# Rounding by VectorE's integer outputs, and back to floats on ScalarE, in a feed-forward block with a piecewise-linear GELU

**Profile.** How to read it: one execution, slowest core, us unless ns; L and a number is a source line. 1 busy time by engine, 2 the same in 40 slices (tenths; PEclk the granted TensorE clock), 3 DMA queues, 4 the chain that set the end, 5 groups by cost and what they waited for, 6 DMA issues and landing times.

```text
span 387.7 us, 4998 instructions
## 1 busy us (share of the span) xinstructions
PE 367.8 (95%) x1744; PEld 278.0 (72%) x1744; DVE 330.9 (85%) x627; ACT 211.1 (54%) x342; POOL 35.5 (9%) x35
## 2 busy tenths in 40 slices
PE   0989999999999999999999999999999999999994
PEld 0556454555688978658888988875789988987883
DVE  0169999999999999999769999999765756999997
ACT  3203665473526299584243489845144159859850
POOL 5210600000120040001002010001001100010000
PEclk9999999999999999999999999999999999999998
DMA  4590200030000020000010000000000000000002
GB/s 121 184 423 21 55 0 0 2 109 1 2 0 0 2 54 3 0 1 2 0 56 1 0 2 0 2 2 0 20 35 0 2 0 2 1 2 1 0 2 109
DMA packets 4393, 11.77 MB, mean 30 GB/s; under 512 B 1040, under 2 KB 1424, under 8 KB 3984
## 3 DMA queue, kind: packets, MB, share of 16 engines
q1 hardware_dynamic: 3600, 9.34, 6.3%
q0 software_dynamic: 768, 2.11, 2.0%
HBM read 9.35 MB, written 2.10 MB: 30 GB/s over the span
## 4 chain that ended last, share of the span: by engine, by line
PE 71%; issue 12%; DVE 11%; POOL 2%; ACT 2%; DMA 1%; POOLq 0%; DVEq 0%; ACTq 0%
PE pf L1880 17%; PE pa L1873 10%; PE pf L2077 7%; PE pa L1880 7%; PE pf L1873 5%; PE pa L1992 5%; PE pf L2057 4%; PE pa L2077 3%; PE pa L1923 2%; PE pf L1992 2%; PE pa L1886 2%; PE pa L1965 1%; PE pf L2006 1%; PE pf L1886 1%; DVE conv L1046 1%
## 5 line engine op out<-in xcount | busy, mean ns | idle before, releaser
L2077 PE MATMUL pf<-wf,ring 128*128 128x256 f32 x192 | 43.8, 379 | 0.0
L2077 PEld LDWEIGHTS pf<-wf,ring 128*128 128x128 f32 x192 | 36.1, 190 | 5.5 <-issue 0.5
L556 ACT ACTIVATE sact<-pf 128x512 f32<-128x512 f32 (+1 forms) x18 | 10.8, 598 | 28.9 <-PE pf L1880 28.7
L2057 PE MATMUL pf<-w_hi,ring_r 128*128 128x256 f32 x132 | 24.5, 282 | 0.0
L580 ACT ACTIVATE ring_i<-pf,b 128x512 int32<-128x512 f32 x24 | 16.3, 685 | 10.9 <-PE pf L1880 4.8
L2057 PE MATMUL pf<-w_lo,ring_r 128*128 128x256 f32 x72 | 20.5, 289 | 1.0 <-DVE ring_r L1194 1.0
L1880 PE MATMUL pf<-fx_hi,wup_lo 128*128 128x512 f32 x66 | 21.2, 402 | 0.0
L2057 PEld LDWEIGHTS pf<-w_hi,ring_r 128*128 128x128 f32 x132 | 20.7, 189 | 0.0
L1880 PE MATMUL pf<-fx_hi,wup_hi 128*128 128x512 f32 x66 | 20.7, 394 | 0.0
L1880 PE MATMUL pf<-fx_lo,wup_hi 128*128 128x512 f32 x66 | 20.7, 394 | 0.0
L413 POOL TENSOR_TENSOR msz<-msz,vecs 128x4 f32<-128x4 f32 x4 | 5.6, 1404 | 157.1 <-ACT msz L539 157.1
(11 more groups left out here) (299 smaller groups left out, 966.3 us busy)
## 6 DMA issues: line engine op xcount, KB each, us to landing
out<-resid SPq DMA_DIRECT2D x8, 256.0 KB, 2.0
wup_lo_raw<-w_up SPq DMA_DIRECT2D x1, 1408.0 KB, 8.1
wf_lo_raw<-w_f SPq DMA_DIRECT2D x1, 1024.0 KB, 11.6
wf<-w_f SPq DMA_DIRECT2D x1, 1024.0 KB, 4.7
wqkv_lo_raw<-w_qkv SPq DMA_DIRECT2D x1, 768.0 KB, 4.1
w_lo_raw<-w SPq DMA_DIRECT2D x1, 768.0 KB, 9.6
wmix<-w_mix SPq DMA_DIRECT2D x1, 512.0 KB, 5.2
wexp_lo_raw<-w_exp SPq DMA_DIRECT2D x1, 256.0 KB, 3.0
```

The lines of the kernel that those rows point to most:

```text
L2057: mm = nc.tensor.matmul(ps[:, c0:c0 + D], x[:, j, cols], w[:, j, :], start=False, stop=(j == UP - 1 and p == 1), skip_group_check=True)
L2077: mm = nc.tensor.matmul(FPS[c][t // 2][:, (t % 2) * D:(t % 2 + 1) * D], F[c].hq[:, g % 4, t * P:(t + 1) * P], wf2[:, g, :], start=(g == 0 ...
```

**Old kernel.**

- time, median of 3 runs: 388.55 us (388.24 to 389.44)
- profiled execution: 389.54 us, span 387.7 us
- TensorE (PE) busy: 367.8 us, 95%
- VectorE (DVE) busy: 330.9 us, 85%
- ScalarE (ACT) busy: 211.1 us, 54%

**Task.**

```python
def float2fix(x, mantissa_bits):
    s = jnp.float32(2.0 ** mantissa_bits)
    q = jnp.round(x * s) / s
    return x + jax.lax.stop_gradient(q - x)

def pwlin_gelu_basic(x, mantissa_bits_in, mantissa_bits_out):
    xq = float2fix(x, mantissa_bits_in)
    y = jnp.interp(xq, _PWL_X, _PWL_Y)
    y = jnp.where(xq > 4.0, xq, jnp.where(xq < -4.0, jnp.float32(0.0), y))
    return float2fix(y, mantissa_bits_out)
```

**Change tried.** Two roundings leave VectorE's own instructions. The interpolation multiplies by 256 and writes its sum as int32 into the tile of the left GELU values; a new ScalarE instruction per group, `hidden_out`, turns it into a float scaled by 1/256; `round_hidden` goes. At a chunk's end the bias (times 256, made once by `bias_256`) is added into an int32 tile, and the sum with the residual scales it back; `final_round` goes. The waits follow the new owners of the tiles. All engines' programs are in a new order (about half of the diff's lines); below is the order of ScalarE, VectorE and TensorE near the end, cut.

```diff
             def gelu_left(c, g):
                 act.wait_ge(seg_ok, KF * c + g + 1)
                 if g >= 2:
-                    act.wait_ge(yq_ok, KF * c + g - 1)
+                    act.wait_ge(hq_ok, KF * c + g - 1)
...
+            def hidden_out(c, g):
+                act.wait_ge(yq_ok, KF * c + g + 1)
+                if g >= 4:
+                    act.wait_ge(ff_ps, KF * c + g - 3)
+                nc.scalar.activation(F[c].hq[:, g % 4, :], F[c].yq[:, g % 2, :], ACT.Copy, scale=1.0 / 256.0).then_inc(hq_ok, 1)
...
             def rise_by_distance(c, g):
-                nc.vector.tensor_tensor(F[c].dx[:, g % 2, :], F[c].dx[:, g % 2, :], F[c].gr[:, g % 2, :], ALU.mult).then_inc(dxg_ok, 1)
+                nc.vector.scalar_tensor_tensor(F[c].dx[:, g % 2, :], F[c].dx[:, g % 2, :], -1.0 / SEG, F[c].gr[:, g % 2, :],
+                                               ALU.mult, ALU.mult).then_inc(dxg_ok, 1)
 
             def interpolate(c, g):
-                nc.vector.scalar_tensor_tensor(F[c].dx[:, g % 2, :], F[c].dx[:, g % 2, :], -1.0 / (256.0 * SEG), F[c].gl[:, g % 2, :],
+                nc.vector.scalar_tensor_tensor(F[c].yq[:, g % 2, :], F[c].gl[:, g % 2, :], 256.0, F[c].dx[:, g % 2, :],
                                                ALU.mult, ALU.add).then_inc(yq_ok, 1)
-
-            def round_hidden(c, g):
-                dve.wait_ge(yq_ok, KF * c + g + 1)
-                if g >= 4:
-                    dve.wait_ge(ff_ps, KF * c + g - 3)
-                nc.vector.tensor_scalar(F[c].hq[:, g % 4, :], F[c].dx[:, g % 2, :], ROUND_256, ROUND_256, ALU.add, ALU.subtract
-                                        ).then_inc(hq_ok, 1)
...
-                nc.vector.tensor_tensor(fin[:, cut].rearrange("p (t n) -> p t n", n=D), FPS[c][i][:, :].rearrange("p (t n) -> p t n", n=D),
-                                        b2_sb[:, :].unsqueeze(1).broadcast_to([P, 2, D]), ALU.add).then_inc(fin_ok, 1)
-
-            def final_round(c, i):
-                fin = F[c].fin
+                nc.vector.scalar_tensor_tensor(fin[:, cut].rearrange("p (t n) -> p t n", n=D),
+                                               FPS[c][i][:, :].rearrange("p (t n) -> p t n", n=D), 256.0,
+                                               b2_256[:, :].unsqueeze(1).broadcast_to([P, 2, D]), ALU.mult, ALU.add).then_inc(fin_ok, 1)
...
-                nc.vector.tensor_tensor(H[c][:, cut], fin[:, cut], H[c][:, cut], ALU.add).then_inc(fino_ok, 1)
+                nc.vector.scalar_tensor_tensor(H[c][:, cut], F[c].fin[:, cut], 1.0 / 256.0, H[c][:, cut], ALU.mult, ALU.add
+                                               ).then_inc(fino_ok, 1)
...
+            act3_split(3, 2)
+            act3_split(3, 3)
+            up_silu(3, 4)
+            up_silu(3, 5)
+            act3_split(3, 4)
+            act3_split(3, 5)
             segment_number(2, 0)
             quantised(2, 0)
-            segment_number(2, 1)
             gelu_left(2, 0)
             gelu_right(2, 0)
...
-            up_silu(3, 4)
-            up_silu(3, 5)
-            act3_split(3, 3)
-            act3_split(3, 4)
-            act3_split(3, 5)
...
             act3_split(3, 3)
             act3_split(3, 4)
             act3_split(3, 5)
+            distance(2, 0)
+            gelu_rise(2, 0)
+            rise_by_distance(2, 0)
...
+            up(3, 2)
+            up(3, 3)
             n_in(2, 0)
             n_in(2, 1)
-            up(3, 2)
-            up(3, 3)
+            up(3, 4)
+            up(3, 5)
             hidden(2, 0)
+            z_in(3, 0)
             hidden(2, 1)
-            up(3, 4)
+            down(3, 0)
```

More of the change, by code:

```diff
@@ L633, in _ @@
             norm_in(1, 1)
+            local_out(0, 0)
+            local_out(0, 1)
             keys_in(1, 0)
@@ L710, in _ @@
             act.wait_ge(b1s_ok, 2)
             quantised(0, 0)
+            segment_number(0, 0)
+            gelu_left(0, 0)
+            gelu_right(0, 0)
             segment_number(0, 1)
             quantised(0, 1)
-            values_in(2, 1)
-            gelu_left(0, 0)
-            gelu_right(0, 0)
+            quantised(0, 2)
+            gelu_left(0, 1)
+            gelu_right(0, 1)
             segment_number(0, 2)
             z_square(1, 0)
-            quantised(0, 2)
+            local_out(2, 0)
@@ L720, in _ @@
+            hidden_out(0, 0)
+            segment_number(0, 3)
             widen(2)
[L721 to L724, removed]
+            quantised(0, 3)
             local_out(2, 1)
+            gelu_left(0, 2)
+            gelu_right(0, 2)
+            quantised(0, 4)
+            segment_number(0, 4)
+            hidden_out(0, 1)
             gate_tanh(2, 0)
-            quantised(0, 3)
-            gelu_left(0, 2)
@@ L729, in _ @@
             gate_tanh(2, 1)
-            gelu_right(0, 2)
+            quantised(0, 5)
             gelu_left(0, 3)
             gelu_right(0, 3)
-            segment_number(0, 4)
-            quantised(0, 4)
+            z_square(1, 1)
+            segment_number(0, 5)
+            hidden_out(0, 2)
+            gelu_left(0, 4)
+            quantised(0, 6)
             attn_out(2, 0)
+            hidden_out(0, 3)
             attn_out(2, 1)
-            gelu_left(0, 4)
             gelu_right(0, 4)
-            z_square(1, 1)
@@ L759, in _ @@
             domain_rows(3)
+            token_in(3, 0)
+            token_in(3, 1)
             up_silu(1, 0)
@@ L801, in _ @@
             segment_number(1, 2)
+            quantised(1, 2)
+            quantised(1, 3)
             segment_number(1, 3)
-            quantised(1, 3)
+            hidden_out(1, 0)
             gelu_left(1, 2)
-            local_out(3, 0)
             gelu_right(1, 2)
+            hidden_out(1, 1)
+            gelu_left(1, 3)
             segment_number(1, 4)
-            local_out(3, 1)
-            gelu_left(1, 3)
-            gelu_right(1, 3)
             quantised(1, 4)
             widen(3)
+            hidden_out(1, 2)
+            gelu_right(1, 3)
             gelu_left(1, 4)
@@ L815, in _ @@
             segment_number(1, 5)
+            local_out(3, 0)
+            local_out(3, 1)
             gelu_right(1, 4)
+            segment_number(1, 6)
+            quantised(1, 6)
             z_square(2, 0)
             z_square(2, 1)
-            segment_number(1, 6)
-            quantised(1, 6)
+            gate_tanh(3, 0)
+            hidden_out(1, 3)
             gelu_left(1, 5)
             gelu_right(1, 5)
-            gate_tanh(3, 0)
-            gelu_left(1, 6)
+            z_mean(2)
             gate_tanh(3, 1)
-            gelu_right(1, 6)
+            hidden_out(1, 4)
             segment_number(1, 7)
             quantised(1, 7)
-            z_mean(2)
             attn_out(3, 0)
+            gelu_left(1, 6)
+            hidden_out(1, 5)
+            gelu_right(1, 6)
+            gelu_left(1, 7)
             attn_out(3, 1)
-            gelu_left(1, 7)
             gelu_right(1, 7)
-            mix_tanh(3, 0)
             z_split(2, 0)
             z_split(2, 1)
+            mix_tanh(3, 0)
+            hidden_out(1, 6)
+            hidden_out(1, 7)
             up_silu(2, 0)
+            up_silu(2, 1)
             mix_tanh(3, 1)
-            up_silu(2, 1)
             up_silu(2, 2)
             act3_split(2, 0)
+            up_silu(2, 3)
             act3_split(2, 1)
+            z_square(3, 0)
             act3_split(2, 2)
-            z_square(3, 0)
-            up_silu(2, 3)
             act3_split(2, 3)
+            up_silu(2, 4)
             z_square(3, 1)
-            up_silu(2, 4)
             up_silu(2, 5)
@@ L904, in _ @@
             quantised(3, 0)
+            segment_number(3, 1)
             gelu_left(3, 0)
+            quantised(3, 1)
             gelu_right(3, 0)
-            quantised(3, 1)
-            segment_number(3, 1)
-            segment_number(3, 2)
             gelu_left(3, 1)
             gelu_right(3, 1)
+            hidden_out(2, 6)
+            hidden_out(2, 7)
             quantised(3, 2)
+            segment_number(3, 2)
+            segment_number(3, 3)
+            hidden_out(3, 0)
+            quantised(3, 3)
+            hidden_out(3, 1)
             gelu_left(3, 2)
             gelu_right(3, 2)
-            segment_number(3, 3)
-            quantised(3, 3)
-            quantised(3, 4)
             gelu_left(3, 3)
             gelu_right(3, 3)
+            quantised(3, 4)
             segment_number(3, 4)
+            segment_number(3, 5)
+            hidden_out(3, 2)
+            quantised(3, 5)
             gelu_left(3, 4)
+            hidden_out(3, 3)
             gelu_right(3, 4)
[L923 to L926, removed]
             gelu_left(3, 5)
             gelu_right(3, 5)
+            segment_number(3, 6)
+            quantised(3, 6)
+            hidden_out(3, 4)
+            segment_number(3, 7)
             gelu_left(3, 6)
             gelu_right(3, 6)
+            hidden_out(3, 5)
             quantised(3, 7)
```

(220 more changed lines are left out.)

422 lines of the change are left out of this document (179 added, 243 removed).

**Estimate beforehand.** TensorE was taken to bound the kernel until about 340 us, VectorE the last stage, with ScalarE taking over after the change. 388.6 - 1 - 4.2 - 0.9 + 1.8 gave about 384.3 us, range 378.5 to 389.5 us.

**Effect.** The kernel now needs 0.64% less time.

| | before | after |
|---|---|---|
| time, median of 5 runs each, same chip | 388.44 us | 386.57 us |
| ratio, with its 95% interval | 1 | 0.9936 (0.9921 to 0.9951) |
| profiled execution, span | 387.7 us | 384.8 us |
| VectorE busy, ScalarE busy | 330.9, 211.1 us | 317.7, 225.2 us |

The account below looks back on a forecast made before the run.

Parts of the forecast that it names:

- the largest term: Last stage: some 12 hidden-group roundings leave VectorE's path, 0.35 us each, 4.2 us saved.
- the 1.8 us taken back for ScalarE: Last stage: about 1.5 us lost as ScalarE takes over the pace, some 0.3 us by the last group's slower conversion.
- The step that failed: GELU groups of chunks 2 and 3: VectorE, busy 22.00 of 22 us, sets the pace; TensorE waits for rounded groups.
- The step on the result roundings: Very end: the last two result roundings on VectorE, 0.43 us each, stand alone; removing them saves 0.9 us.
- the 1 us for the roundings of chunks 0 and 1: Hidden groups of chunks 0 and 1: roundings lie mostly under TensorE's work; removing them saves 1 us.
- ScalarE does fill up: Last stage: 17.99 us plus 8 conversions of 0.55 us makes 22.4 us on ScalarE, against about 19 on VectorE.
- the opposite forecast of 392 us: Last 16 groups: ScalarE stalls for VectorE's sums, 0.3 us more per group, about 392 us; chance of slower 0.16.
- The 1.5 us given back for ScalarE's pace: Last stage: ScalarE, filled by conversions, takes over the pace and gives back about 1.5 us of the gain.
- The switches between the two functions: Chunks 2 and 3: chunk 3's SiLU all passes before chunk 2's GELUs, saving function switches; no size given.

Follow-up runs that it names:

- the two twins: Changed kernel with half the columns of ScalarE's conversions, or of VectorE's GELU differences, left out in ten last-stage groups; ratios 0.9931 and 0.9921 of before.

**Why the prediction was right about the direction and wrong about the source.**

The forecast was 384.3 us, 4.3 us under the 388.6 us that it started from. Measured were 386.57 us, less than before by 1.9 us by the medians and by 2.5 us by the ratio of 0.9936. The direction, the range and the end of the sum held; the largest term did not. That the time still fell into the range is in part luck: the 4.2 us forecast for the last stage were mostly not there, nor were the 1.8 us taken back for ScalarE, and the new order gave about 0.6 us early on that had no term.

**The main cause of the outcome: TensorE sets the pace from its first products to the last matmul, and the change takes no work from it.** It has 1744 matmuls in both kernels, and its products waited for other engines 4.5 us in all before and 4.4 us after, behind the first gathered rows. So what VectorE no longer does is hardly felt. By the two traces the result is 1.07 us from behind the last matmul, where VectorE works alone, and 1.0 us by which TensorE is done sooner. Of the 1.0 us, 0.6 are there by 107 us, where TensorE's waits are no shorter (2.2 us before, 2.5 after, from 22 us on) and the cause within the new order is not shown. Another 0.5 come from 306 us to the last matmul: from 318 us to the end its weight loads waited 1.4 us before the change and 0.7 us after it. In between 0.1 us was lost, by a wait of 0.46 us that the traces of two kernels with the same program up to there do not have; in these the lead grew by 0.4 us instead. When ScalarE's work in ten groups of the last stage was cut by 2.2 us, or VectorE's by 2.7, the time stayed within 0.6 us of the changed kernel's (0.9931 and 0.9921 of before against 0.9936). In the traces ScalarE's 2.2 us gave TensorE nothing from 306 us on and VectorE's 2.7 gave it 0.4, all ahead of 351 us; the last 30.50 us up to the last matmul were the same in all three.

**The step that failed: that VectorE sets the pace of the last stage and TensorE, shown busy, only waits there.** VectorE was busy 22.00 of 22 us from 350 to 372 us before, and the forecast took this for the limit: 12 roundings of 0.35 us, 4.2 us (half of the 0.75 us read for two is 0.375). But two engines can both be full. TensorE's products followed one another there at the same 1.73 us (eight records of the second product) and 1.39 us (six of a hidden group) in both kernels, and from 306 us to the last matmul the kernel took 76.66 us before and 76.15 after: 0.5 us in place of 4.2. The chain of waits of the kernel before also ran through VectorE in the last stage, in pieces of about half a microsecond, and so seems to bear the forecast out. But such a chain is followed back from what ended last through whatever released each step, and of two engines that run side by side it names one. The list of TensorE's own waits was the view to ask. The Trainium skill has this step in "Perfetto Trace Analysis", section "Optimization Strategy": on the engine for which one optimises, find the gaps and what each of them waits for. On TensorE this gives 1.4 us here, where 4.2 us were forecast.

**The step on the result roundings was right.** The two roundings of 0.43 us at the very end were forecast at 0.9 us. With the result roundings alone folded into their neighbours, in the old order, the kernel took 387.98 against 389.05 us, 1.07 us less, all of it behind the last matmul, where a half now needs two VectorE instructions in place of three.

**Of the 1 us for the roundings of chunks 0 and 1 at most 0.4 us came.** Their groups lie between 142 and 306 us. There the changed kernel's lead over the one before, counted from the end of chunk 0's correction at 22 us, went from 0.63 to 0.51 us, and in the traces of the two kernels with the same program up to there, without the wait of 0.46 us, it rose to about 1.05 us. With the hidden rounding put back on VectorE directly behind each sum, in the new order, it fell from 0.64 to 0.18 us. How much of this is the roundings and how much the order is not separated. The lead of 0.6 us that was there before arises ahead of 107 us, in the new order and ahead of the first rounded group; with that early order alone put in front of the old one (and the result roundings folded) the same 0.62 us were there at that point, and were lost right behind it to a wait of 1.2 us. The forecast had no term for the order there.

**ScalarE does fill up, as forecast, but costs nothing by it here.** From 350 to 372 us it was busy 20.98 of 22 us (22.4 were forecast), fuller than VectorE with 19.97, and it waits for VectorE's sums: 9.9 us in chunks 0 to 2 alone, as the waits of the kernel after show:

```profile
ACT ring L603 <- DVE ring_i L1292: 9.9, 8, 2.5
```

These waits, on which the opposite forecast of 392 us rested, do not reach TensorE: no wait for a conversion is in its lists. The 1.5 us given back for ScalarE's pace was therefore wrong as a term, and hid a part of the 4.2 us that were not there. The switches between the two functions fell from 12 to 10 table loads of 1.28 us, which saves ScalarE time and, as it does not set the pace, the kernel none that these runs show.

**What the forecast did not see: the move and the new order only work together.** The new order with the hidden rounding put back on VectorE took 390.44 us, 1.0039 of before and about 1% over the changed kernel, in good part because VectorE then made chunk 3's normalised rows too late for TensorE. The old order with all the new operations took 392.26 us, 1.0086 of before, in good part because ScalarE then read the hidden groups out of PSUM too late. Each half costs. With the 1.07 us of the result roundings and the 0.6 us of the early order taken off, about 0.8 us of the 2.5 are left to both halves together. What the moved roundings would give with an order made for them and the old early part was not tried. The 3 to 4 us by which the move pays in the new order are not its worth against the kernel before; they are what that order loses without it.

**What to carry to other kernels.**

Before work is taken from a full engine, ask what the engine with the most indispensable work waits for, and for how long in the stretch in question. In the last 70 us here that sum was 1.4 us, and 0.5 us came of it, though 13 us of work left VectorE in the whole kernel. What stands alone behind the last matmul was worth its whole duration here (1.07 us went with two roundings of 0.43 us) and can be tried by itself. In a kernel with hand-ordered programs, operations moved to another engine can need a new order, as here, and an experiment that takes back only one of the two measures the mismatch rather than the worth of either.

**What was not expected of the hardware.**

The time at which TensorE's clock rises to its upper level (2.4 GHz) differs from run to run, and moves the whole kernel. The first chunk's expansion, the same eight records, before and then after, in the timeline of TensorE:

```profile
12.53 5.38 PE L1873 MATMUL pa<-conv,wexp_lo_raw 128*128 128x512 f32 x8 [0.50 <-ACT conv L449]
```

```profile
12.39 4.64 PE L1869 MATMUL pa<-conv,wexp_lo_raw 128*128 128x512 f32 x8 [0.50 <-ACT conv L452]
```

The traces' clock records begin, at full speed, at 15.98 us before and at 14.35 us after, in the midst of this product. A record of it takes up to 1191 ns ahead of that moment and 592 ns behind it, so the product took 5.38 against 4.64 us, while the second chunk's same product takes 3.70 us in both. In the eleven traces of this case that moment lies between 13.51 and 16.20 us (at 15.97 and 13.51 us in the two twins, which are the same program up to there), and chunk 0's correction, which needs this product, ended between 21.35 and 22.73 us. The kernel before itself took 388.05 to 389.88 us in 23 runs. So 0.88 us of the 2.9 us between the two spans belong to the start and not to the change: 0.74 us to this product and 0.14 to the first gathered rows. The Trainium skill has the same in "TensorE: Matmul & The Clock Gate", section "What's actually happening": the number of matmuls at the lower clock changes between runs of one kernel. The traces of the twins agree: four records of this product are slow in the one and one in the other.

VectorE's integer output is nearly free here: 691 against 684 ns for the sum. And the time of one instruction on GpSimd differs between executions: the same one took 2.60 us in the changed kernel's trace and 2.00 us in the twins'.
